# Order of the gather loads in the last stretch of a mixture-of-experts kernel: higher rows between the sixth and the seventh load of lower rows

### What is the reference?

```python
x = x + channel_attention(_ln_c(x), ...)      # 8 heads, attention over channels
t = _to_tokens(x)                             # 16384 tokens of 128
xf = _ln_t(t)
top_w, top_i = top_k(xf @ Wg + bg, 2)         # softmax over the two
out = 0
for e in range(8):
    h = gelu(xf @ W1[e] + b1[e])              # 128 -> 512
    out = out + w_dense[:, e:e+1] * (h @ W2[e] + b2[e])   # 512 -> 128
x = _from_tokens(t + out, x)
```

### What was edited?

Of the twelve loads of lower rows that SyncE issues ahead of the table reads, six stay there. The other six are issued after the higher rows of images 0 to 3, ahead of the wait for the last matmul. `HIGH_EARLY` is 4, `AHEAD` is 12.

```diff
@@ -55,6 +55,7 @@
 AHEAD = 12
 ATTIC = 4
+FIRST_LOW = 6
@@ -429,13 +430,15 @@
             for j in range(2):
                 sp.wait_ge(outs_sent[j], lasts[E - 2] * (16 * SUBT) + (16 * SUBT + 16))
-            for n in range(AHEAD):
+            for n in range(FIRST_LOW):
                 load_low(n)
             sp.wait_ge(S["last_ready"], 2)
             so_far = [sp.value_load(table[0:1, PAIRS_OF_LAST + n:PAIRS_OF_LAST + n + 1], min_val=0, max_val=MOST)
                       for n in range(IMAGES - 1)]
             for n in range(IMAGES):
                 if n == HIGH_EARLY:
+                    for later in range(FIRST_LOW, AHEAD):
+                        load_low(later)
                     sp.wait_ge(S["down_done"], all_pairs * UNITS)
```

### Where does the old version spend its time?

One profiled execution on the slowest core, in us unless ns is written; L12 is line 12 of the kernel. 1 busy time (PEld: TensorE's weight loads), 2 busy tenths in 40 slices (PEclk: granted clock), 3 DMA queues, 4 the chain that ended last, 5 costly groups with the idle time before them and its releaser, 6 DMA issues.

```text
span 882.0 us, 16974 instructions
## 1 busy us (share of the span) xinstructions
PE 713.7 (81%) x4193; PEld 655.5 (74%) x4193; DVE 660.3 (75%) x2164; ACT 534.3 (61%) x1195; POOL 560.0 (63%) x555
## 2 busy tenths in 40 slices
PE   5777666776777652099999999999999999999674
PEld 4566555555665541099999999999999899999663
DVE  3588888888788774367777777777877777778586
ACT  3565555554655441077777778777777777777400
POOL 1027777777777777777676667666776676667600
PEclk9787999999899866599999999999999999999866
DMA  5144636253443312432324234225432622225998
GB/s 198 49 133 128 198 125 198 91 181 104 149 135 115 128 67 80 146 97 82 123 79 161 89 111 135 91 77 168 134 118 79 215 79 83 81 87 197 401 404 359
DMA packets 55639, 125.10 MB, mean 142 GB/s; under 512 B 13337, under 2 KB 29506, under 8 KB 55586
## 3 DMA queue, kind: packets, MB, share of 16 engines
q1 hardware_dynamic: 32162, 77.28, 26.9%
q0 software_dynamic: 17088, 35.69, 11.8%
q10 hardware_dynamic: 6336, 11.54, 3.5%
HBM read 65.49 MB, written 58.97 MB: 141 GB/s over the span
## 4 chain that ended last, share of the span: by engine, by line
PE 56%; DVE 21%; POOL 9%; issue 6%; DMA 5%; ACT 2%; SPq 1%; DVEq 0%; POOLq 0%; ACTq 0%
POOL rows L1241 7%; PE pR L458 7%; PE pM L463 7%; PE pM L464 7%; PE pM L465 7%; DVE stats L837 4%; PE pT L465 4%; PE pT L463 4%; PE pT L464 3%; PE pX L463 3%; PE pX L465 3%; PE pX L464 3%; PE pX L543 3%; DMA images<-outs 2%; DVE images L934 2%
## 5 line engine op out<-in xcount | busy, mean ns | idle before, releaser
L1263 POOL DMA_INDIRECT outs<-y_tm,orow x276 | 304.9, 1105 | 145.5 <-DVE y_tm L1165 81.3
L1241 POOL DMA_INDIRECT rows<-f_tm,slot x256 | 250.5, 979 | 133.7 <-issue 78.1
L1137 DVE TENSOR_TENSOR hl<-t_cm,hh 128x768 fp32r<-128x768 f32 x184 | 176.6, 960 | 47.2 <-ACT hh L779 44.0
L463 PE MATMUL pM<-hh,weights 128*128 128x384 f32 x368 | 127.7, 347 | 0.0
L464 PE MATMUL pM<-hl,weights 128*128 128x384 f32 x368 | 123.8, 336 | 0.0
L465 PE MATMUL pM<-hh,weights 128*128 128x384 f32 x368 | 123.8, 336 | 0.0
L769 ACT ACTIVATE t_cm<-pT,cols 128x384 f32<-128x384 f32 x184 | 97.1, 579 | 38.7 <-PE pT L465 38.6
L769 ACT ACTIVATE t_cm<-pX,cols 128x384 f32<-128x384 f32 x184 | 96.7, 573 | 0.0
L779 ACT ACTIVATE hh<-t_cm 128x768 fp32r<-128x768 f32 x92 | 77.9, 847 | 29.6 <-PE pM L465 24.7
L1125 DVE TENSOR_TENSOR xl<-pR,xh 128x384 fp32r<-128x384 f32 x92 | 51.2, 556 | 29.9 <-ACT xh L760 29.4
L784 ACT ACTIVATE y_cm<-pM,cols 128x384 f32<-128x384 f32 x92 | 53.6, 583 | 27.7 <-PE pM L465 27.7
(11 more groups left out here) (207 smaller groups left out, 1605.3 us busy)
## 6 DMA issues: line engine op xcount, KB each, us to landing
xg<-rows SPq DMA_DIRECT2D x92, 199.5 KB, 2.4
images<-in_x SPq DMA_DIRECT2D x32, 512.0 KB, 4.2
x2d<-images SPq DMA_DIRECT2D x16, 512.0 KB, 3.7
images<-x2d SPq DMA_DIRECT2D x16, 512.0 KB, 6.4
out<-images ACTq DMA_DIRECT2D x16, 512.0 KB, 7.4
rows<-z SPq DMA_DIRECT2D x16, 399.0 KB, 3.7
images<-outs SPq DMA_DIRECT2D x10, 512.0 KB, 10.8
outs<-y_tm,orow POOLq DMA_INDIRECT x276
```

The costliest lines, as they stand in the source:

```text
L463: pe.matmul(dst, ah, bh, start=start, stop=False)
L1137: ve.tensor_tensor(hl[half][:, :], h[half][:, 0:HALF * TILE], hh[half][:, :].bitcast(F32), ALU.subtract)\
L1241: po.indirect_dma_start(rows[:, :], bass.IndirectOffsetOnAxis(ap=slot[par][:, k, s:s + 1], axis=0), f_tm[par][:, s, :], None).then_inc(row ...
L1263: po.indirect_dma_start(outs[:, :], bass.IndirectOffsetOnAxis(ap=orow[j][:, s:s + 1], axis=0), y_tm[j][:, s, :], None).then_inc(outs_sent[ ...
```

### How long did it take before?

| what | value |
|---|---|
| time, median of 3 runs | 885.26 us |
| time of the profiled execution | 883.78 us |
| its span | 882.0 us |
| PE busy over the span | 713.7 us (81%) |
| DVE busy | 660.3 us (75%) |
| POOL busy | 560.0 us (63%) |
| ACT busy | 534.3 us (61%) |
| chain that ended last, PE and DVE | 56% and 21% |
| GB/s in the last four of the 40 slices | 197, 401, 404, 359 |

### Did it help?

Change in run time: +0.46%.

| | before | after |
|---|---|---|
| time, median of 6 runs each | 885.06 us | 889.06 us |
| span of the profiled execution | 882.0 us | 886.8 us |
| first lower load goes out | 812.17 us | 814.55 us |
| from there to the end | 69.8 us | 72.2 us |

The ratio is 1.0046 with a 95% interval of 1.003 to 1.0062: the change makes the kernel slower by 2.7 to 5.5 us.

The account below looks back on a forecast made before the run. The prediction took the DMA engines, full at 417 GB/s from 820 us on, as the limit: 885.3 us, plus 2.0 for unused DMA time, minus 0.3 for earlier VectorE additions, gave 887.0 us, range 884.8 to 889.3.

Parts of the forecast that it names:

- The DMA engines bound the stretch and no lost DMA time comes back: From 820 us on the DMA engines are full at 417 GB/s to the last stores, so unused time is never regained.
- That the last additions wait for the DMA engines: At the kernel's end, the last additions wait for DMA; the eleventh stands 2.63 us for its higher rows.
- The reads take 8.5 us and the next load goes out 11.5 us after the first: On SyncE, six loads' issue ends near 815.2 us, table reads end near 823.7, and the next load goes out then.
- The queues run dry 11.1 us after the first load: In the DMA queues behind the six lower loads, queued work runs out at about 823.3 us.
- The balance of bytes: From 812 to 823.7 us the engines can move 3.85 MB; six loads, scatters and a row load make 3.7 MB.
- The hole costs 2.0 us: After the queues run dry, some 2 us of DMA time go unused, a little of it filled by scatters.
- 1.5 us from the next load's issue until the new loads stream: After the table reads, new loads are estimated to need 1.5 us until they stream.
- VectorE begins its additions up to 1 us earlier, worth 0.3 us: In the last two turns scatters may land sooner, VectorE's additions begin up to 1 us earlier; 0.3 us taken off.
- The sum, 887.0 us: Whole kernel: 885.3 + 2.0 - 0.3 = 887.0 us, range 884.8 to 889.3; chance of slower by over 0.2% 0.51.

### Why the kernel got slower, and what the prediction had right and wrong

The change makes the kernel 4.0 us slower (2.7 to 5.5). The main cause is shown: SyncE is busy with 8.5 us of table reads between two groups of loads. These reads were covered by twelve queued loads and are now covered by only six. Six loads last 11 us from the first one, but the next goes out 12.3 us after it, and so the DMA engines run half empty for 4 us. Their share falls from 1.03 to 0.62 and 0.49 in the stretches 10 to 14 us after the first lower load. This hole lacks 2.0 us of DMA time, and the time from the first lower load to the end grows from 69.8 to 72.2 us. Over the first 60 us of it the engines moved 379 GB/s in place of 396, which makes 2.4 us.

Three runs tie the two together. With the loads in their old order and only the reads moved behind the sixth, the hole was 2.1 us, the time to the end 72.1 us and the median 888.4 us. With three loads ahead of the reads the hole was 4.1 us and the time to the end 74.5 us. With nine ahead of them there was no hole and the time to the end was 69.3 us (69.8 us counted from the same point of the work), though higher rows still went ahead of lower ones. So no cost of the order itself shows in this stretch. The median of that last kernel, 1.5 us above before's (0 to 3.2), leaves room for a small one.

In the changed order the reads are not the only thing that holds the next load. The higher rows that go first wait for scatters of the last expert. With the reads taken out of the way the next load still went out only 11.1 us after the first, and a hole of 1.5 us was left. Either of the two is enough to outlast six loads: the reads alone did so in the old order, the scatters alone in this one.

Point by point:

- *The DMA engines bound the stretch and no lost DMA time comes back.* Right in the main. After the hole the share stays between 0.94 and 1.06 in every two microseconds for the next 50 us, and VectorE's additions wait 8.5 us for loads where they waited 4.1 us. That loads, stores and scatters share one supply, the Trainium skill says in "DMA: Bandwidth & Descriptors", section "Issuing engines are not separate DMA queues": DMAs of all the issuing engines run on the same 16 DMA engines and interleave. The trace agrees: from 850.55 to 876.55 us SyncE's loads (6.5 MB) and ScalarE's stores (4.4 MB) together moved 419 GB/s, no more than the 418 GB/s of loads and scatters between 822.55 and 824.55 us, when no stores were on the way. An idle stretch is lost to that sum when nothing else fills it: between 826.55 and 828.55 us the engines moved only 94 GB/s, with scatters on the way. That the last additions wait for the DMA engines holds less well. Of the sixteen before, only the tenth and the eleventh waited; the last five follow each other at VectorE's own pace of 2.3 us, and the engines are full only until about 874 us, 8 us before the end. The hole reaches the end because it makes the eleventh late, 54.1 us after the first lower load where it was 50.7 us.
- *The reads take 8.5 us and the next load goes out 11.5 us after the first.* Nearly right in size. The fifteen reads stand 0.56 us apart (818.2 to 826.1 us for fourteen steps), as before, but the issue of six loads took 3.6 us, not 3.0, so the next went out 12.3 us after the first. The Trainium skill gives about 600 ns as the floor of a `tensor_load` ("DMA: Bandwidth & Descriptors", section "Latency and other measured facts"); this trace has 0.56 us, a little less. What the prediction left out is the wait for scatters behind the reads, which would have held this load until 11.1 us even with no reads.
- *The queues run dry 11.1 us after the first load.* Right to about 0.2 us: they were still full at 10 us and at 0.93 in the microsecond after, then at 0.32. The balance of bytes, 3.7 MB at the rates of the rows before, was good enough.
- *The hole costs 2.0 us.* Right in size, 2.0 us by the DMA share and 2.4 us by the bytes, but two errors offset each other. It was thought to be 1.9 us long and almost empty, with 1.5 us from the next load's issue until the new loads stream, an estimate that no row of the kernel before shows. The trace after has 2.2 us for that (issue at 826.82 us, 172 GB/s in the half microsecond up to 829.05 us, 393 GB/s in the one from there) and a hole about 3.5 us long that is partly filled, by scatters and by what the loads still moved.
- *VectorE begins its additions up to 1 us earlier, worth 0.3 us.* The first addition did begin 22.5 us after the first load, against 23.8 us before, 1.3 us sooner. It was worth nothing: VectorE's waits for loads grew from 4.1 to 8.5 us.
- *The sum, 887.0 us.* Inside the range that was given, 884.8 to 889.3 us, and only 0.2 us from its upper end. The measured difference is 4.0 us (2.7 to 5.5) against the 1.7 us forecast: the hole comes to 2.4 us in the profile, the 0.3 us taken off for VectorE didn't come, and the rest was not in the sum. In the profiled run such a rest lies ahead of the first lower load, which went out at 814.55 us against 812.17 and 813.08 us in two profiles of the kernel before. Most of it was there long before the last stage: a fill of spare rows that starts at 692.76 us before starts at 694.79 us. Nothing that runs there was changed in the source.

What stays open is this rest of 1 to 2 us. It shows in all four kernels that have the reads between two groups of lower loads. Their medians are 4.0, 3.2, 5.4 and 1.5 us above before's (six loads first, the old order, three and nine loads first), and their times from the first lower load to the end are only 2.4, 2.3, 4.7 and -0.5 us above it. But its place differs. In the profile of the changed kernel it arises in the second stage. With nine loads first the second stage ran as before up to 692.66 us, and SyncE then waited 1.9 us for scatters of the seventh expert, ahead of the first lower load, as it did in the old order with split reads. Whether this is spread between executions, or something that the edit does to the program as a whole, wasn't settled.

Two more kernels had the reads ahead of the second stage instead. They kept tensor work waiting for rows there and cost 4 to 5 us at that place, so their times, 893.3 us with six loads first and 890.3 us with nine, can't be used for the order. The second of them had no hole and yet took 71.8 us from the first lower load to the end. Over the first 60 us its DMA engines moved as much as before (396 GB/s), so the 2 us arose in the last 12 us and not where the loads were reordered; the reason wasn't found.

### What carries over to other kernels?

Before loads on a queue are moved apart or reordered, look at what else the issuing engine does between them: register reads, waits and branches are free only as long as the bytes already queued outlast them. Count it: bytes queued divided by the rate in the profile's rows must exceed the time to the next issue plus what new loads need to fill the engines (2.2 us here, from the load at 826.82 us until the engines were full again at 829.05 us). When a setup step is moved out of the way, ask the same question of the place it is moved to.

### What did the runs show of the hardware that was not expected?

- A read of one register from SBUF on SyncE costs 0.56 us of its time, though the instruction itself lasts 0.27 us: the register operations behind it (0.15 us) and the gaps are the rest. Fifteen of them are worth 3.5 MB of DMA traffic at 417 GB/s.
- The same fifteen reads cost nothing behind twelve loads, 2.0 to 2.1 us of DMA time behind six, 4.1 us behind three, and 4.7 us at the start of the second stage, where the loads they delayed were small (0.2 MB) but were waited for at once.
- Two executions of one kernel agreed in the 70 us from the first lower load to the end to 0.1 us, while the 812 us ahead of it differed by 0.9 us. A stretch counted from an event close to the change is the sharper measure for a change in the last stage, as long as the event stands at the same point of the work: in two other kernels a 1.9 us wait ahead of it let 0.2 MB go first, worth 0.5 us. And one unexplained case of 2 us in the last 12 us shows that a single profile doesn't decide on a microsecond.
